# Value maxima and their sum behind the first normalised rows, one low half on GpSimd, keys split before the second statistics

## The chip, the cores and the metric

The program runs on all eight NeuronCores of one Trainium2 chip. Each core takes two of the sixteen batches and works alone; the weights are copied to each. The metric is the device time in microseconds (us) of the slowest core.

## The reference

`B, C, N = 16, 256, 2048`; the context `ctx` has 512 columns.

```python
u = layernorm(x)                                  # over N
q, k, v = Wq @ u, Wk @ ctx, Wv @ ctx              # per batch
att = softmax(q.T @ k / sqrt(C))                  # over the 512 context columns
x = x + Wskip @ u + (att @ v.T).T
y = layernorm(x)
x = x + y @ W.T + bias + SCALE * sum_n lora_weights[n] * (y @ A[n].T) @ B[n].T
```

## The kernel before

Rows of `x` lie on partitions: each of the two batches of a core is two tiles of 128 rows by 2048 columns. Batch and 512-column block make eight attention steps `s`; after them come the feed-forward products, which fill the rest of the span. Every product in fp16 is made of three passes (`three_passes`, L872 to L874): operands are split into a high and a low fp16 half, so each split costs one instruction of ScalarE (the high half, `..._hi`) and one of VectorE or GpSimd (the low half, `..._lo`, a subtraction). A split needs a power-of-two scale, made from the largest magnitude of the whole matrix. VectorE takes row maxima (L525), TensorE spreads them over the partitions with a matmul against a matrix of ones (`whole_sum`, L895), and VectorE makes the scale from what that wrote (`power_of_two`, L529 to L536, called by `keys_scale` and `values_scale`).

Each engine carries out its list in the order in which the code is written, and waits at semaphores in it. No planner stands between. The lists around the change, for step 0:

- TensorE: `keys(0)`, `values(0)`, the keys' `whole_sum`, `keys(1)`, `values(1)` (L881, L888; `values(1)` waits for `k_lo`), the values' `whole_sum` into bank 1, then `energies(0)`: four tiles `t` of six matmuls each, into banks 0 to 3. Then for each tile a transpose of the probabilities (L1028), the skip product `skip(0)`, `energies(1)` and the attention product.
- VectorE: statistics of `x` (L608), the deviation, `first_normalise` (L633), the keys' low halves (L553), the low halves of the first normalised rows (`first_normalised_lo`, L638), maxima of the skip weights and of the values (`values_max`), `values_scale`, the next rows (`normalise(1)`, L659), the values' low halves (L553), then `softmax(0)`: `negated_max` (L664, L666), `skip_lo(0)`, `probabilities` (L671, L673).
- ScalarE: high halves (L278 keys, L394 first rows, L282 skip weights, L284 values, L321 later rows), copies out of banks (L290, L295), exponentials (L326).
- GpSimd: low halves of the normalised rows from step 1 on (L475).

`energies(0)` waits for `xn_lo` (both low halves of step 0), for `k_lo`, and before tile 1 for `v_scaled`, since the sum stands in bank 1 until VectorE has read it.

Of the kernel before, what the change touches and what calls it, by code (L numbers as in the profile page):

```python
# [26 lines left out]
ALU = mybir.AluOpType  # L27
# [8 lines left out]
def xattn_ffn(nc, x, ctx_, wq, wk, wvT, wskipT, lora_aT, lora_bT, lora_w, wT, bias, out):  # L36
# [14 lines left out]
    with ExitStack() as stack:  # L51
# [3 lines left out]
        def sem(name):  # L55
            return stack.enter_context(nc.semaphore(name))
# [108 lines left out]
        sqrt_done = sem("sqrt_done")  # L165
        wsk_hi, wsk_lo = sem("wsk_hi"), sem("wsk_lo")
        bn_done, mv_done, veps_done, rstd_done = (sem(n) for n in ("bn_done", "mv_done", "veps_done", "rstd_done"))
        xn_done, xn_hi, xn_lo = sem("xn_done"), sem("xn_hi"), sem("xn_lo")
        e_done, max_done, nmax_done = sem("e_done"), sem("max_done"), sem("nmax_done")
        exp_done, rinv_done, prob_done = sem("exp_done"), sem("rinv_done"), sem("prob_done")  # L170
        t_done, pT_hi, pT_lo = sem("t_done"), sem("pT_hi"), sem("pT_lo")
# [283 lines left out]
        @block.gpsimd  # L455
        def _(pool):
            pool.memset(ident[:], 0.0).then_inc(ident_zero, 1)
            pool.wait_ge(ident_zero, 1)
            pool.affine_select(out=ident[:], in_=ident[:], compare_op=ALU.not_equal, fill=1.0, base=0,
                               pattern=[[-1, P]], channel_multiplier=1).then_inc(ident_ok, 1)  # L460
            pool.memset(minus_half[:], -0.5).then_inc(half_ok, 1)
            pool.wait_ge(half_ok, 1)

            def inverse_deviation():
                pool.wait_ge(veps_done, CT + 1)
                pool.tensor_tensor(rstd[:, 1, :], veps[:], minus_half[:], ALU.pow).then_inc(rstd_done, 1)

            def inverse_deviation2(b):
                pool.wait_ge(veps2_done, b + 1)
                pool.tensor_tensor(rstd2[:, b, :], veps2[:, b, :], minus_half[:], ALU.pow).then_inc(rstd2_done, 1)  # L470

            def normalised_lo(s):
                for t in range(CT):
                    pool.wait_ge(xn_hi, CT * s + t + 1)
                    pool.tensor_tensor(xn[:, s % 2, 1, t, :], xn32[:, t, :], xn[:, s % 2, 0, t, :],  # L475
                                       ALU.subtract).then_inc(xn_lo, 1)

            def add_bias(rt):
                rows = xb[:, rt // CT, rt % CT, :]
                pool.tensor_tensor(rows, rows, bias_sb, ALU.add).then_inc(biased, 1)  # L480

            def difference(lo, raw, hi, ready, n, done):
                pool.wait_ge(ready, n)
                pool.tensor_tensor(lo, raw, hi, ALU.subtract).then_inc(done, 1)  # L484

            normalised_lo(1)

            for s in range(S):
                if s == 4:
                    inverse_deviation2(0)  # L490
                if s + 2 < S:
                    normalised_lo(s + 2)
                if s == 1:
                    inverse_deviation()
                if s == 2:
                    difference(kk[1][:, 1].rearrange("p t m -> p (t m)"), k_raw,
                               kk[1][:, 0].rearrange("p t m -> p (t m)"), k_hi, CT + 1, k_lo)
                    difference(b_split[:, 1, :], b_raw, b_split[:, 0, :], b_hi, 1, b_lo)
                if s == 3:
                    difference(vT[1][:, 1].rearrange("p t c -> p (t c)"), v_raw,  # L500
                               vT[1][:, 0].rearrange("p t c -> p (t c)"), v_hi, 3, v_lo)
                    difference(a_split[:, 1, :], a_raw, a_split[:, 0, :], a_hi, 1, a_lo)
                if 4 <= s < 4 + WC:
                    c = s - 4
                    difference(w_part_of(0, c, 1), w_chunk(c), w_part_of(0, c, 0), w_hi, c + 1, w_lo)

            inverse_deviation2(1)
            pool.wait_ge(yn_done, RT)
            pool.wait_ge(bias_in, 16)
            for rt in range(RT):  # L510
                add_bias(rt)
# [3 lines left out]
        def _(dve):  # L515
# [44 lines left out]
                chain(last)  # L560
                dve.tensor_scalar(k0_rows, k_part[:, 0:1], k_part[:, 1:2], None, ALU.max).then_inc(k_max, 1)

            def values_max():
                dve.wait_ge(wsk_in, 16)
                row_max(wsk_rows, wsk_raw)
                dve.wait_ge(v_done, 1)
                for t in range(2):
                    last = row_max(v_part[:, t:t + 1], bank[6 + t][:, :])
                chain(last)
                chain(dve.tensor_scalar(v1_max, v_part[:, 0:1], v_part[:, 1:2], XS / PS, ALU.max, ALU.mult))  # L570
                dve.tensor_scalar(v0_rows, v1_max, wsk_rows, None, ALU.max).then_inc(v_max, 1)
# [61 lines left out]
                dve.tensor_scalar(xn32[:, t, :], xb[:, 0, t, cols(0)], mv[:, 0, t, 0:1], rstd[:, 0, t:t + 1],  # L633
                                  ALU.subtract, ALU.mult).then_inc(xn_done, 1)

            def first_normalised_lo(t):
                dve.wait_ge(xn_hi, t + 1)
                dve.tensor_tensor(xn[:, 0, 1, t, :], xn32[:, t, :], xn[:, 0, 0, t, :], ALU.subtract).then_inc(xn_lo, 1)  # L638

            def second_stats(t):  # L640
                dve.wait_ge(x_in[1][t], 16)
# [10 lines left out]
            def normalise(s):  # L652

                b, j = divmod(s, STEPS)
                if b:
                    dve.wait_ge(rstd_done, 1)
                dve.wait_ge(xn_lo, CT * s)
                for t in range(CT):
                    dve.tensor_scalar(xn32[:, t, :], xb[:, b, t, cols(j)], mv[:, b, t, 0:1], rstd[:, b, t:t + 1],  # L659
                                      ALU.subtract, ALU.mult).then_inc(xn_done, 1)  # L660
# [99 lines left out]
            keys_scale(0, bank[0][:, 0:1])  # L760
            first_inverse(0)
            first_normalise(0)
            first_stats(1)
            first_keys_lo()
            first_normalised_lo(0)
            first_stats(2)
            first_stats(3)
            first_variance(1)
            first_inverse(1)
            first_normalise(1)  # L770
            values_max()
            first_normalised_lo(1)
            dve.wait_ge(v_all, 1)
            values_scale(0, bank[1][:, 0:1])
            normalise(1)
            first_values_lo()
            softmax(0, lambda: skip_lo(0))
# [92 lines left out]
        def _(pe):  # L870
# [59 lines left out]

            def energies(s):
                b = s // STEPS
                pe.wait_ge(xn_lo, CT * (s + 1))
                pe.wait_ge(k_lo, b + 1)
                for t in range(NT):
                    if s:
                        pe.wait_ge(pT_lo, NT * (s - 1) + t + 1)
                    elif t == 1:
                        pe.wait_ge(v_scaled, 1)
                    elif t == 2:  # L940
                        pe.wait_ge(k_out, CT)
                    for k in range(CT):
                        mm = three_passes(ebank[t][:, :],
                                          [xn[:, s % 2, q, k, t * P:(t + 1) * P] for q in range(2)],
                                          [kk[b][:, q, k, :] for q in range(2)], k == 0, k == CT - 1)
                    mm.then_inc(e_done, 1)
# [68 lines left out]
            keys(1)  # L1015
            pe.wait_ge(k_lo, 1)
            values(1)
            pe.wait_ge(v_max, 1)
            whole_sum(bank[1][:, 0:1], v0_rows).then_inc(v_all, 1)
            energies(0)  # L1020
            pe.wait_ge(ident_ok, 1)

# [112 lines left out]
```

## Time and profile before

| | us |
|---|---|
| median of 3 runs | 362.86 (361.94 to 363.50) |
| the profiled execution | 362.29 |
| span of its slowest core (core 5) | 360.4 |
| spans of the other cores | 356.6 to 358.9 |
| TensorE busy on core 5 | 340.6 (95%) |
| VectorE busy | 225.4 (63%) |
| GpSimd busy | 65.2 (18%) |

A span runs from a core's first to its last instruction; the 1.9 us between 360.4 and 362.29 lie outside it. The granted clock of TensorE is a share: 1.00 is its 2.4 GHz level, 0.50 its 1.2 GHz level, and a value between them is a slice that holds some of both. A row's busy time can overlap the next row's, so that distances from start to start are what the engine needs per instruction.

### The profile page before, as it was taken

To read this page: it belongs to the slowest core of one execution; us is meant where nothing else is said; L and a number is where in the kernel's file an instruction comes from. 1 tells how busy PE (TensorE), PEld (TensorE's weight loads), DVE (VectorE), ACT (ScalarE), POOL (GpSimd) and SP (SyncE) were. 2 spreads that over 40 slices of the span, in tenths; PEclk is the share of its full clock that TensorE was granted. 3 is DMA by queue.
4 is the path that set the end of the run, shared out by engine and by line. 5 is a ranking of instruction groups with operands and counts; after the bars stand their busy time and mean duration, and the time that the engine had idled before them with its cause. 6 is when DMAs were issued, how large, how long until landed. Compare 5 with 4: busy or idle time off the path is not lost.

```text
span 360.4 us, 4152 instructions; the slowest of 8 cores (356.6 to 360.4 us)
## 1 busy us (share of the span) xinstructions
PE 340.6 (95%) x1668; PEld 172.1 (48%) x1668; DVE 225.4 (63%) x396; ACT 133.3 (37%) x188; POOL 65.2 (18%) x36
## 2 busy tenths in 40 slices
PE   6986899979899989999999999999999999999995
PEld 2453445535344545567465644444444444444442
DVE  0298998979798897995934294944729356310101
ACT  1036665497975759683031260005200061000000
POOL 0001120204445172245008910000000000000000
PEclk9698999999999999999999999999999999999999
DMA  7989600000000030313220036510636201000000
GB/s 196 309 306 348 240 0 3 0 0 0 3 0 2 0 116 0 118 25 110 100 95 23 3 123 226 185 50 0 235 116 177 87 0 58 31 0 29 31 29 29
DMA packets 7058, 30.67 MB, mean 85 GB/s; under 512 B 896, under 2 KB 1152, under 8 KB 4224
## 3 DMA queue, kind: packets, MB, share of 16 engines
q1 hardware_dynamic: 6896, 30.15, 24.7%
q10 hardware_dynamic: 144, 0.26, 0.3%
q8 instruction: 13, 0.21, 0.3%
q14 instruction: 5, 0.04, 0.0%
HBM read 26.21 MB, written 4.19 MB: 84 GB/s over the span
## 4 chain that ended last, share of the span: by engine, by line
PE 71%; DVE 18%; ACT 7%; DMA 2%; issue 1%; DVEq 0%
PE bank L872 22%; PE bank L874 22%; PE bank L873 22%; DVE rowmax L664 3%; DVE arena L782 3%; ACT w_split L331 2%; DVE stats L608 2%; PE bank L954 2%; DVE prob L673 2%; PE bank L881 2%; DMA yT_store<-in_wq 2%; DVE xn L659 2%; PE bank L1028 1%; DVE stats L698 1%; DVE scalars L525 1%; DVE nmax L666 1%
## 5 line engine op out<-in xcount | busy, mean ns | idle before, releaser
L872 PE MATMUL bank<-arena 128*128 128x512 f16 x128 | 49.3, 385 | 4.4 <-DVE arena L782 4.1
L874 PE MATMUL bank<-arena 128*128 128x512 f16 x128 | 49.2, 385 | 0.0
L873 PE MATMUL bank<-arena 128*128 128x512 f16 x128 | 49.0, 383 | 0.0
L873 PE MATMUL bank<-arena,yT_store 128*128 128x512 f16 x128 | 48.5, 379 | 0.0
L874 PE MATMUL bank<-arena,yT_store 128*128 128x512 f16 x128 | 48.5, 379 | 0.0
L874 PE MATMUL bank<-w_split,yT_store 128*128 128x512 f16 x128 | 48.5, 379 | 0.0
L873 PE MATMUL bank<-w_split,yT_store 128*128 128x512 f16 x128 | 48.5, 379 | 0.0
L872 PE MATMUL bank<-arena,yT_store 128*128 128x512 f16 x128 | 48.5, 379 | 0.0
L872 PE MATMUL bank<-w_split,yT_store 128*128 128x512 f16 x128 | 48.5, 379 | 0.0
L326 ACT ACTIVATE prob<-bank,nmax,scalars 128x512 f32<-128x512 f32 x32 | 24.9, 777 | 23.0 <-DVE nmax L666 23.0
L751 DVE SCALAR_TENSOR_TENSOR xb<-bank,scalars,xb 128x512 f32<-128x512 f32 x16 | 12.0, 751 | 30.3 <-PE bank L874 30.0
L743 DVE SCALAR_TENSOR_TENSOR xb<-bank,scalars,xb 128x512 f32<-128x512 f32 x16 | 11.9, 746 | 28.7 <-PE bank L874 28.7
L369 ACT ACTIVATE arena<-w_raw,scalars 128x2048 f16<-128x2048 f32 x8 | 15.4, 1991 | 39.1 <-DVE scalars L727 39.1
L475 POOL TENSOR_TENSOR arena<-xn,arena 128x512 f16<-128x512 f32 x14 | 15.9, 1156 | 73.0 <-ACT arena L321 73.0
L720 DVE TENSOR_REDUCE scalars<-w_raw 128x1 f32<-128x2048 f32 x12 | 27.4, 2283 | 0.8 <-DMA w_raw<-in_wT 0.6
L782 DVE TENSOR_TENSOR arena<-bank,arena 128x512 f16<-128x512 f32 x32 | 19.9, 683 | 10.1 <-ACT arena L412 10.1
L553 DVE SCALAR_TENSOR_TENSOR arena<-w_raw,scalars,arena 128x2048 f16<-128x2048 f32 x8 | 20.2, 2523 | 4.1 <-ACT arena L369 4.1
L872 PEld LDWEIGHTS bank<-arena 128*128 128x128 f16 x128 | 12.6, 99 | 20.8 <-issue 7.2
L484 POOL TENSOR_TENSOR w_split<-w_raw,w_split 128x2048 f16<-128x2048 f32 x4 | 16.3, 4073 | 31.2 <-ACT w_split L366 31.2
L664 DVE TENSOR_REDUCE rowmax<-bank 128x1 f32<-128x512 f32 x32 | 21.8, 681 | 0.2 <-PE bank L874 0.2
L480 POOL TENSOR_TENSOR xb<-xb,yn 128x2048 f32<-128x2048 f32 x4 | 17.9, 4516 | 20.4 <-DMA yn<-in_bias 20.4
L369 ACT ACTIVATE w_split<-w_raw,scalars 128x2048 f16<-128x2048 f32 x4 | 7.7, 1990 | 34.4 <-DVE scalars L727 34.4
(142 smaller groups left out, 526.1 us busy)
## 6 DMA issues: line engine op xcount, KB each, us to landing
w_raw<-in_wT SPq DMA_DIRECT2D x16, 1024.0 KB, 5.5
out_x<-xb SPq DMA_DIRECT2D x16, 256.0 KB, 4.0
xb<-in_x SPq DMA_DIRECT2D x3, 1024.0 KB, 17.5
yT_store<-in_ctx SPq DMA_DIRECT2D x2, 512.0 KB, 7.9
yT_store<-in_lora_aT SPq DMA_DIRECT2D x1, 1024.0 KB, 23.1
yn<-in_lora_bT SPq DMA_DIRECT2D x1, 1024.0 KB, 24.2
yn<-in_bias SPq DMA_DIRECT2D x1, 1024.0 KB, 4.6
xb<-in_x SPq DMA_DIRECT2D x1, 512.0 KB, 11.6
```

The lines of the kernel that those rows point to most:

```text
L326: act.activation(prob[:, t, :], ebank[t][:, :], ACT.Exp, bias=nmax[:, t:t + 1], scale=escale[s // STEPS], accum_out=rsum[:, t:t + 1]).then ...
L369: act.activation(w_part_of(q, c, 0), w_chunk(c), ACT.Copy, scale=w_sc[q % 2].scale).then_inc(w_hi, 1)
L475: pool.tensor_tensor(xn[:, s % 2, 1, t, :], xn32[:, t, :], xn[:, s % 2, 0, t, :], ALU.subtract).then_inc(xn_lo, 1)
L480: pool.tensor_tensor(rows, rows, bias_sb, ALU.add).then_inc(biased, 1)
L484: pool.tensor_tensor(lo, raw, hi, ALU.subtract).then_inc(done, 1)
L553: return dve.scalar_tensor_tensor(out=lo, in0=raw, scalar=scale, in1=hi, op0=ALU.mult, op1=ALU.subtract)
L664: dve.tensor_reduce(rowmax[:, t:t + 1], ebank[t][:, :], AX_X, ALU.max).then_inc(max_done, 1)
L720: chain(dve.tensor_reduce(w_part[:, c:c + 1], w_chunk(c), AX_X, ALU.max, apply_absolute_value=True))
L782: dve.tensor_tensor(pT[:, 1, :, t * P:(t + 1) * P], ebank[t][:, :].rearrange("p (m n) -> p m n", m=MT), pT[:, 0, :, t * P:(t + 1) * P], AL ...
L872: pe.matmul(dst, lhs[0], rhs[0], start=first, stop=False)
L873: pe.matmul(dst, lhs[0], rhs[1], start=False, stop=False)
L874: return pe.matmul(dst, lhs[1], rhs[0], start=False, stop=last)
```

## The change

On VectorE the two `first_keys_lo` now stand ahead of `first_stats(1)`; the low half of the first tile of normalised rows is no longer there but on GpSimd; `values_max` is cut in two, with the maximum of the skip weights (`skip_max`) ahead of the remaining `first_normalised_lo` and the two maxima of the values behind it. On TensorE the values' `whole_sum` moves from before `energies(0)` to between its tiles 1 and 2, into bank 3; tile 3 waits for `v_scaled` in place of tile 1. The second low half has a semaphore of its own (`xn_lo0`), so waits on `xn_lo` count one less.

```diff
@@ gpsimd
+            def first_normalised_lo():
+                pool.wait_ge(xn_hi, 1)
+                pool.tensor_tensor(xn[:, 0, 1, 0, :], xn32[:, 0, :], xn[:, 0, 0, 0, :], ALU.subtract).then_inc(xn_lo, 1)
...
+            first_normalised_lo()
             normalised_lo(1)
@@ vector
-            def values_max():
+            def skip_max():
                 dve.wait_ge(wsk_in, 16)
                 row_max(wsk_rows, wsk_raw)
+
+            def values_max():
                 dve.wait_ge(v_done, 1)
...
-            def first_normalised_lo(t):
-                dve.wait_ge(xn_hi, t + 1)
-                dve.tensor_tensor(xn[:, 0, 1, t, :], xn32[:, t, :], xn[:, 0, 0, t, :], ALU.subtract).then_inc(xn_lo, 1)
+            def first_normalised_lo():
+                dve.wait_ge(xn_hi, 2)
+                dve.tensor_tensor(xn[:, 0, 1, 1, :], xn32[:, 1, :], xn[:, 0, 0, 1, :], ALU.subtract).then_inc(xn_lo0, 1)
...
             first_normalise(0)
+            first_keys_lo()
             first_stats(1)
-            first_keys_lo()
-            first_normalised_lo(0)
             first_stats(2)
             first_stats(3)
             first_variance(1)
             first_inverse(1)
             first_normalise(1)
+            skip_max()
+            first_normalised_lo()
             values_max()
-            first_normalised_lo(1)
             dve.wait_ge(v_all, 1)
-            values_scale(0, bank[1][:, 0:1])
+            values_scale(0, bank[3][:, 0:1])
@@ tensor, energies(s)
-                pe.wait_ge(xn_lo, CT * (s + 1))
+                pe.wait_ge(xn_lo, CT * s + 1)
+                pe.wait_ge(xn_lo0, 1)
...
-                    elif t == 1:
-                        pe.wait_ge(v_scaled, 1)
                     elif t == 2:
                         pe.wait_ge(k_out, CT)
+                        pe.wait_ge(v_max, 1)
+                        whole_sum(bank[3][:, 0:1], v0_rows).then_inc(v_all, 1)
+                    elif t == 3:
+                        pe.wait_ge(v_scaled, 1)
...
-            pe.wait_ge(v_max, 1)
-            whole_sum(bank[1][:, 0:1], v0_rows).then_inc(v_all, 1)
             energies(0)
```

VectorE from the second `first_normalise` to the read of the values' sum, before (`xn_hi` is ScalarE's high half, `v_all` the sum that TensorE wrote):

```order
L633 TENSOR_SCALAR xn<-xb,mv,rstd 128x512 [waits dve_chain]
L525 TENSOR_REDUCE scalars<-yT_store 128x1 [waits wsk_in]
L525 TENSOR_REDUCE scalars<-bank 128x1 [waits v_done]
L525 TENSOR_REDUCE scalars<-bank 128x1
L570 TENSOR_SCALAR scalars<-scalars 128x1 [waits dve_chain]
L571 TENSOR_SCALAR scalars<-scalars 128x1 [waits dve_chain]
L638 TENSOR_TENSOR arena<-xn,arena 128x512 [waits xn_hi]
L529 TENSOR_SCALAR scalars<-bank 128x1 [waits v_all]
```

The same place of VectorE in the changed kernel:

```order
L640 TENSOR_SCALAR xn<-xb,mv,rstd 128x512 [waits dve_chain]
L530 TENSOR_REDUCE scalars<-yT_store 128x1 [waits wsk_in]
L645 TENSOR_TENSOR arena<-xn,arena 128x512 [waits xn_hi]
L530 TENSOR_REDUCE scalars<-bank 128x1 [waits v_done]
L530 TENSOR_REDUCE scalars<-bank 128x1
L577 TENSOR_SCALAR scalars<-scalars 128x1 [waits dve_chain]
L578 TENSOR_SCALAR scalars<-scalars 128x1 [waits dve_chain]
L534 TENSOR_SCALAR scalars<-bank 128x1 [waits v_all]
```

The low half has moved ahead of the values' maxima, and nothing stands any more between the last of these and the read of the sum.

TensorE from the end of `values(1)` to the second tile of `energies(0)`, before:

```order
L888 MATMUL bank5<-yT_store 128x256 x4
L895 MATMUL bank1<-scalars,ones 128x1 [waits v_max]
L872 MATMUL bank0<-arena 128x512 [waits k_lo,xn_lo]
L873 MATMUL bank0<-arena 128x512
L874 MATMUL bank0<-arena 128x512
...
L872 MATMUL bank1<-arena 128x512 [waits v_scaled]
```

TensorE from the same point to the fourth tile in the changed kernel:

```order
L897 MATMUL bank5<-yT_store 128x256 x4
L881 MATMUL bank0<-arena 128x512 [waits k_lo,xn_lo0,xn_lo]
...
L881 MATMUL bank1<-arena 128x512
...
L904 MATMUL bank3<-scalars,ones 128x1 [waits v_max,k_out]
L881 MATMUL bank2<-arena 128x512
...
L881 MATMUL bank3<-arena 128x512 [waits v_scaled]
```

The sum has moved behind the twelve matmuls of the tiles 0 and 1.

## Rows read from the trace of the kernel before

**Rows 1.** Spans and mean granted clock of cores:
```profile
core 4: 358.2 us, clock 0.990
core 5: 360.4 us, clock 0.985
```

**Rows 2.** Timeline of VectorE, core 5: start, us, line, out<-in, count, [idle before]
```profile
28.18 0.55 DVE L633 TENSOR_SCALAR xn<-xb,mv,rstd 128x512 f32<-128x512 f32 x1
...
29.23 1.28 DVE L525 TENSOR_REDUCE scalars<-bank 128x1 f32<-128x512 f32 x2
...
30.93 0.68 DVE L638 TENSOR_TENSOR arena<-xn,arena 128x512 f16<-128x512 f32 x1
...
31.52 0.15 DVE L529 TENSOR_SCALAR scalars<-bank 128x1 f32<-128x1 f32 x1
...
35.00 0.68 DVE L664 TENSOR_REDUCE rowmax<-bank 128x1 f32<-128x512 f32 x1
...
38.71 0.48 DVE L673 TENSOR_SCALAR prob<-prob,rinv 128x512 f32<-128x512 f32 x1
```

**Rows 3.** The same timeline for TensorE and ScalarE, core 5:
```profile
20.81 1.26 ACT L278 ACTIVATE arena<-bank,scalars 128x512 f16<-128x512 f32 x2 [0.44 <-DVE scalars L544]
...
24.73 3.72 PE L888 MATMUL bank<-yT_store 128*128 128x256 f32 x16 [1.34 <-DVE arena L553]
...
28.76 0.63 ACT L394 ACTIVATE arena<-xn 128x512 f16<-128x512 f32 x1 [1.56 <-DVE xn L633]
...
31.06 0.38 PE L895 MATMUL bank<-scalars,ones 128*128 128x1 f32 x2 [2.61 <-DVE scalars L571]
...
31.66 0.39 PE L872 MATMUL bank<-arena 128*128 128x512 f16 x1 [0.22 <-DVE arena L638]
...
39.34 0.63 PE L1028 MATMUL bank<-ident,prob 128*128 128x128 f32 x4 [0.64 <-DVE prob L673]
...
40.69 1.85 PE L1028 MATMUL bank<-ident,prob 128*128 128x128 f32 x12 [0.72 <-DVE prob L673]
```

**Rows 4.** The chain that ended last, core 5: start, us on the chain, what
```profile
22.18 1.20 DVE stats L608 x2
...
24.68 0.60 DVE arena L638
...
34.40 0.43 PE bank L873
...
42.53 0.21 PE bank L872
...
55.52 0.75 DVE xb L691
```

**Rows 5.** Slices of core 4: TensorE busy, (matmuls), granted clock, DMA share, GB/s
```profile
37.00:38.00 1.00, 1.00 (x6) 0.73 0.93 352
...
40.00:41.00 1.00, 1.00 (x4) 0.56 0.79 287
```

**Rows 6.** VectorE's timeline on core 4:
```profile
34.99 0.49 DVE L673 TENSOR_SCALAR prob<-prob,rinv 128x512 f32<-128x512 f32 x1
...
53.25 0.75 DVE L691 SCALAR_TENSOR_TENSOR xb<-bank,scalars,xb 128x512 f32<-128x512 f32 x1 [1.66 <-PE bank L874]
```

**Rows 7.** VectorE's timeline on core 7:
```profile
31.12 0.68 DVE L664 TENSOR_REDUCE rowmax<-bank 128x1 f32<-128x512 f32 x1
...
34.78 0.49 DVE L673 TENSOR_SCALAR prob<-prob,rinv 128x512 f32<-128x512 f32 x1
```

**Rows 8.** TensorE's timeline on core 7:
```profile
35.41 1.05 PE L1028 MATMUL bank<-ident,prob 128*128 128x128 f32 x4 [2.27 <-DVE prob L673]
36.76 2.54 PE L1028 MATMUL bank<-ident,prob 128*128 128x128 f32 x12 [0.30 <-DVE prob L673]
```

**Rows 9.** Slices of core 7, columns as in rows 5:
```profile
35.00:36.00 1.00, 0.59 (x3) 0.73 1.07 344
...
38.00:39.00 1.00, 1.00 (x7) 0.56 1.00 344
```

More of the change, by code:

```diff
@@ L167, in xattn_ffn @@
         bn_done, mv_done, veps_done, rstd_done = (sem(n) for n in ("bn_done", "mv_done", "veps_done", "rstd_done"))
-        xn_done, xn_hi, xn_lo = sem("xn_done"), sem("xn_hi"), sem("xn_lo")
+        xn_done, xn_hi, xn_lo, xn_lo0 = sem("xn_done"), sem("xn_hi"), sem("xn_lo"), sem("xn_lo0")
         e_done, max_done, nmax_done = sem("e_done"), sem("max_done"), sem("nmax_done")
@@ L656, in normalise @@
                     dve.wait_ge(rstd_done, 1)
-                dve.wait_ge(xn_lo, CT * s)
+                dve.wait_ge(xn_lo, CT * s - 1)
+                if s == 1:
+                    dve.wait_ge(xn_lo0, 1)
                 for t in range(CT):
```

## The prediction

> **What bounds the kernel now.** I read the spans first. Core 5 sets the time with 360.4 us [rows 1]. Then the chain that ended last: around the change it runs almost wholly on VectorE, from the statistics at 22.18 us to the softmax of step 0, and goes over to TensorE with the transposes; from 42.53 us TensorE's matmuls follow one another until the attention product of step 0 lets VectorE start its addition at 55.52 us [rows 4]. On core 5 the span ends 360.4 - 55.52 = 304.9 us after that addition starts; on core 4, 358.2 - 53.25 = 304.9 us after [rows 1, 4, 6]. Two cores that come to this point 2.3 us apart have the same rest, so whatever is lost or won before it passes to the end one for one. The question is only when that addition starts.
>
> Within the stretch, VectorE at 31.52 us reads the values' sum [rows 2]. Behind that read, in its order, stand the scale, the next normalised rows, the values' low halves and only then the first row maximum of the softmax, at 35.00 us: 3.48 us of work that has to follow the sum. TensorE had the sum's matmul at 31.06 us, with nothing ahead of it (it had been idle for 2.61 us), and its result was back in 0.46 us [rows 2, 3]; VectorE spent that time on the second low half, from 30.93 us. So the sum's way over TensorE is hidden now, and the time at which it comes back governs the softmax. The first energy matmuls, at 31.66 us, do not: the softmax came to them 3.3 us later.
>
> **The change part by part.** *Low half on GpSimd.* VectorE loses one instruction of 0.60 us on the chain [rows 4], and all behind it comes 0.60 us earlier. GpSimd's list holds nothing else there; the rows are normalised by 22.18 us [rows 4] and its low half is needed at 29.57 (below), so it would have to take several us to be late. Price: nothing.
>
> *Keys split first.* ScalarE ends the keys' high halves at 20.81 + 1.26 = 22.07 us, and VectorE gets there at 22.18 [rows 3, 4]: no wait, or 0.1 at most. The statistics that it passes move back by as much as the split takes and forward by the 0.60. `k_lo` comes 1.20 us earlier, so `values(1)`, which waited 1.34 us for it, starts at 24.73 - 1.20 = 23.53 and is through at 27.25 us. That is worth nothing by itself: ScalarE copies its banks later.
>
> *Low half ahead of the value maxima.* The second normalisation comes at 28.18 - 0.60 = 27.58 us and ScalarE's high half ends at 28.76 + 0.63 - 0.60 = 28.79 us [rows 2, 3]. VectorE fills the time with the skip maximum, waits some 0.1 us and begins the low half at about 28.84. From there TensorE's energies follow by 31.66 - 30.93 = 0.73 us, at 29.57 us: 2.1 us earlier than before. The maxima of the values start at 28.84 + 0.60 = 29.44, and their result is ready after 31.06 - 29.23 = 1.83 us, at 31.27 us, 0.2 us later than before.
>
> *The sum between tiles 1 and 2.* This is the term that decides. TensorE takes its list in order, so the sum waits for the twelve matmuls of tiles 0 and 1. At the full clock one takes 0.21 to 0.22 us [rows 4], twelve 2.6 us: the sum gets its turn at 29.57 + 2.6 = 32.2 us, 0.9 us after its input was ready, and VectorE reads it 0.46 us later, at 32.62 us. VectorE has nothing between 31.27 and 32.62 us, because everything that could fill the time (normalisation, values' low halves, softmax) is queued behind this read. Against 31.52 us that is +1.10. At half clock a matmul takes 0.43 us [rows 4] and twelve 5.1 us: the read would come at 35.1 us, +3.6.
>
> *The softmax.* It then starts 3.48 us after the read. Its second tile had to wait for TensorE on core 5; without that wait it takes from the first maximum to the first probabilities 34.78 - 31.12 = 3.66 us on core 7, against 38.71 - 35.00 = 3.71 [rows 2, 7]. Gain 0.05. So the transposes come 1.05 us later: first tile 39.34 + 1.05 = 40.4, second 40.69 + 1.05 = 41.7 us [rows 3].
>
> *The clock.* TensorE is now done with the energies early: tiles 2 and 3 behind the sum take another 2.6 us, to about 35.2 us, and then it has nothing until 40.4 us. That idle time of 5.2 us was 0.64 us before [rows 3]. On core 7 the energies also ended early and TensorE stood idle for 2.27 us ahead of the first transposes; its clock then went down to the 1.2 GHz level, and four transposes took 1.05 us in place of 0.63 [rows 3, 8, 9]. On core 4 the same happened: the granted clock was below 1.00 from the 37th to the 41st us, at 0.73, 0.50, 0.50 and 0.56 (the first and the last slice stand in [rows 5]); that is 1.71 us of full-rate work lost. From its first probabilities to the addition core 4 took 53.25 - 34.99 = 18.26 us, core 5, whose matmuls then ran at the full rate, took 55.52 - 38.71 = 16.81 [rows 2, 4, 6]: the price of that stretch was 1.45 us. In the changed kernel the idle time is longer than on either core, so I expect the clock down from the first transposes on, with nothing of the loss falling into waits: I take the whole of the 1.71, 1.7 us. Bounds: 0 if the clock holds, which core 7 speaks against; 3.4 us if it stays down for twice core 4's loss.
>
> How long the clock stays down depends on whether transposes help to raise it. On core 7 nothing but transposes ran from 35.41 to 39.3 us, and the clock came back within the slice from 38 to 39 us [rows 8, 9]. The Trainium skill ("TensorE: Matmul & The Clock Gate", Part 4: PE-mode transpose) says that transposes do not count as work in this respect; by that rule the clock would only come back behind the skip products, and the term would be near 3.4 us. The trace does not agree with it.
>
> **The sum.** +1.05 (sum late) + 1.7 (clock) = +2.75 us. On the profiled execution that is 362.29 + 2.75 = 365.0 us. That execution lies 0.57 us under the median of the runs; since the terms hold for any run, I add them to the median: 362.86 + 2.75 = 365.6 us.
>
> **The rivals.** *The clock is already down for the first two energy tiles.* TensorE is idle from 27.25 to 29.57 us, 2.3 us, where it was 2.61 us before, and then the clock fell: in the chain the matmuls of 34.40 us take 0.43 us [rows 3, 4]. Idle times of 2.3 us and of core 7's 2.27 us are alike. Against it: `values(1)` now joins the keys without its gap of 1.34 us, and a fall that comes only after some of the twelve matmuls costs less than the full 2.5 us. With about 1.8 us more, 362.86 + 2.75 + 1.8 = 367.4 us. Chance 0.25. With the transposes unable to raise the clock, as the rule above has it, it would be 362.86 + 1.05 + 3.4 = 367.3 us; chance 0.05.
>
> *The clock holds in front of the transposes.* Then only the late sum is left: 362.86 + 1.05 = 363.9 us, within half a per cent of no change. For it: one of eight cores could be lucky; against it, the slowest core counts and 5.2 us idle is over twice what brought it down on core 7. Chance 0.15.
>
> *Not slower: the sum is not held up.* If TensorE had the twelve matmuls behind it when the maxima are ready, at 31.27 us, VectorE would read at 31.73, and with the 0.05 the softmax would be 0.16 us late; were the energies to start yet earlier, nothing more could be won than the lead that VectorE has. The deciding point is whether the sum's turn comes before or after 31.27 us; for that the energies would have to start 0.9 us before 29.57, and the low half that releases them cannot. With the clock held too this gives about 363.0, and, should the lead of 0.60 us be kept whole, 362.3 us. Chance 0.05.
>
> **Chances and range.** The forecast has 0.5. About 0.5% (1.8 us) is what a measurement of this kernel can tell from no change: 361.05 to 364.67 us. Faster: 0.02, the far end of the last rival. Same: 0.15 + 0.03 and a part of the forecast in which core 4's price falls short, 0.05: 0.23. Slower: 0.75. The range leaves out a tenth on each side: from 363.5, just under the late sum alone, to 368.3 us, where both clock terms come near their full size (362.86 + 1.05 + 1.9 + 2.5).
>
> **What would show it.** In the changed trace: the second low half ahead of the maxima, energies some 2 us earlier relative to the second normalisation; the read of the sum 4.4 us after that normalisation's old place, with over 1 us of VectorE idle ahead of it, released by TensorE; TensorE idle for about 5 us ahead of the first transposes; a granted clock near 0.50 in the transposes and the skip product; the addition 2 to 4 us later than before, and 304.9 us from there to the end. If VectorE does not wait at the sum, the main term is wrong; if the clock stays at 1.00 behind the idle time, the second is.

## The result and the profile after

The runs of the changed kernel have a median of 365.93 us, those of the kernel before 362.6 us: a ratio of 1.0086, with a 95% interval of [1.0056, 1.0116], about +3.1 us. Runs that a disturbance lengthened, and in profiled executions cores (0 and 1 of the changed kernel, 389.8 and 389.9 us where the other six took 360.8 to 362.6 us, and 2 and 3 of e5), are left out of all times and means here. The rows below are those of cores 4 and 7.

VectorE's timeline on core 4 of the changed kernel, as in [rows 2]; line numbers are some ten higher than before:

```profile
27.23 0.55 DVE L640 TENSOR_SCALAR xn<-xb,mv,rstd 128x512 f32<-128x512 f32 x1
...
28.48 0.69 DVE L645 TENSOR_TENSOR arena<-xn,arena 128x512 f16<-128x512 f32 x1
29.08 1.28 DVE L530 TENSOR_REDUCE scalars<-bank 128x1 f32<-128x512 f32 x2
...
32.17 0.16 DVE L534 TENSOR_SCALAR scalars<-bank 128x1 f32<-128x1 f32 x1 [1.31 <-PE bank L904]
...
34.33 1.41 DVE L558 SCALAR_TENSOR_TENSOR arena<-bank,scalars,arena 128x512 f16<-128x512 f32 x2 [0.45 <-ACT arena L284]
35.65 0.68 DVE L673 TENSOR_REDUCE rowmax<-bank 128x1 f32<-128x512 f32 x1
...
37.35 0.93 DVE L558 SCALAR_TENSOR_TENSOR wsk<-yT_store,scalars,wsk 128x512 f16<-128x512 f32 x1
...
39.23 0.48 DVE L682 TENSOR_SCALAR prob<-prob,rinv 128x512 f32<-128x512 f32 x1
...
57.65 0.75 DVE L700 SCALAR_TENSOR_TENSOR xb<-bank,scalars,xb 128x512 f32<-128x512 f32 x1 [1.66 <-PE bank L883]
```

The low half (28.48) now stands ahead of the maxima (29.08), and VectorE stands still for 1.31 us at the read of the sum (32.17), released by TensorE. Before, the read came without a wait, 3.34 us after the second normalisation [rows 2]; now 4.94 us after it. TensorE's timeline on the same core, as in [rows 3]:

```profile
29.27 0.38 PE L881 MATMUL bank<-arena 128*128 128x512 f16 x1 [2.34 <-issue]
...
31.86 0.28 PE L904 MATMUL bank<-scalars,ones 128*128 128x1 f32 x2
...
34.37 0.38 PE L883 MATMUL bank<-arena 128*128 128x512 f16 x1
39.86 1.08 PE L1038 MATMUL bank<-ident,prob 128*128 128x128 f32 x4 [5.12 <-DVE prob L682]
41.21 2.82 PE L1038 MATMUL bank<-ident,prob 128*128 128x128 f32 x12 [0.27 <-DVE prob L682]
43.83 0.64 PE L881 MATMUL bank<-arena,wsk 128*128 128x512 f16 x1
44.25 0.64 PE L882 MATMUL bank<-arena,wsk 128*128 128x512 f16 x1
44.68 0.62 PE L883 MATMUL bank<-arena,wsk 128*128 128x512 f16 x1
45.11 0.41 PE L881 MATMUL bank<-arena,wsk 128*128 128x512 f16 x1
```

The sum (31.86) stands behind the twelve matmuls that began at 29.27; the energies end at 34.75, and the first transposes come after 5.12 idle us, where it was 0.64 [rows 3]. The first four take 1.08 us in place of 0.63. The slices of core 4 show why (granted clock third from the end, as the last columns of [rows 5] with the shares of all engines ahead of it):

```profile
38.00:39.00 1.00, 0.00 (x0) 0.00 (x0) 0.96 (x3) 0.34 (x2) 0.00 (x0) 0.67 1.00 352
39.00:40.00 1.00, 0.14 (x1) 0.17 (x2) 0.96 (x4) 0.84 (x2) 0.00 (x0) 0.50 1.03 336
...
44.00:45.00 1.00, 1.00 (x4) 0.30 (x2) 0.84 (x2) 0.60 (x1) 0.00 (x0) 0.50 0.00 0
45.00:46.00 1.00, 1.00 (x5) 0.43 (x4) 1.00 (x3) 0.00 (x0) 0.00 (x0) 0.92 0.00 0
```

Behind the idle time the clock is at the 1.2 GHz level for all sixteen transposes and the first three skip products. All eight cores have the same idle time (5.12 or 5.13 us) and half the clock through every transpose. On three of them (0, 2 and 7) the clock was already down in the first energies. Core 7's slices and its read of the sum:

```profile
26.00:27.00 1.00, 1.00 (x5) 0.38 (x4) 0.96 (x3) 0.99 (x4) 0.00 (x0) 0.78 0.94 328
...
29.00:30.00 1.00, 1.00 (x4) 0.48 (x2) 0.00 (x0) 0.00 (x0) 0.00 (x0) 0.51 1.11 360
```

```profile
23.69 0.55 DVE L640 TENSOR_SCALAR xn<-xb,mv,rstd 128x512 f32<-128x512 f32 x1
...
30.32 0.16 DVE L534 TENSOR_SCALAR scalars<-bank 128x1 f32<-128x1 f32 x1 [2.99 <-PE bank L904]
```

There the read comes 6.63 us after the second normalisation, 1.69 later than on core 4.

Core 4's span is 362.6 us, so 304.95 us follow the start of its addition at 57.65, as before. What changed on it lies ahead of that, in a stretch that can be cut at marks which every kernel has. In us, core 5 of before (its first normalisation starts at 21.63) against core 4 of after (21.29), and the mean of the whole stretch over the cores:

| from ... to | before | after | change |
|---|---|---|---|
| first to second normalisation | 6.55 | 5.94 | -0.61 |
| second normalisation to the read of the sum | 3.34 | 4.94 | +1.60 |
| read to the first row maximum | 3.48 | 3.48 | 0 |
| row maximum to the first probabilities | 3.71 | 3.58 | -0.13 |
| probabilities to the addition | 16.81 | 18.42 | +1.61 |
| sum of the rows | 33.89 | 36.36 | +2.47 |
| mean (8 cores before, 6 after) | 34.29 | 36.94 | +2.65 |

### The profile page after: what moved, and what is told of

Its sections match the earlier page's. It is cut to its first block, busy times and chain, and to the rows that moved or that the text cites. A ratio compares the mean times of both kernels' runs of the same rounds, so it can differ in the third digit from the quotient of the medians.

```text
span 389.8 us, 4161 instructions; the slowest of 8 cores (360.8 to 389.9 us)
## 1 busy us (share of the span) xinstructions
PE 367.0 (94%) x1668; PEld 182.3 (47%) x1668; DVE 230.0 (59%) x395; ACT 134.3 (34%) x188; POOL 66.4 (17%) x37
## 4 chain that ended last, share of the span: by engine, by line
PE 82%; DVE 10%; DMA 3%; ACT 2%; issue 2%; SPq 0%; DVEq 0%
PE bank L881 26%; PE bank L882 25%; PE bank L883 25%; DMA xb<-in_x 3%; PE bank L1038 2%; PE bank L966 2%; ACT w_split L331 1%; DVE wsk L558 1%; DVE rowmax L673 1%; DVE stats L615 1%; DVE arena L791 1%; PE bank L897 1%; DVE arena L558 1%; DVE scalars L530 1%; DVE yn L719 1%
## 5 line engine op out<-in xcount | busy, mean ns | idle before, releaser
L881 PE MATMUL bank<-arena 128*128 128x512 f16 x128 | 53.8, 421 | 5.2 <-DVE arena L791 2.8
L882 PE MATMUL bank<-arena 128*128 128x512 f16 x128 | 53.8, 421 | 0.0
L883 PE MATMUL bank<-arena 128*128 128x512 f16 x128 | 53.7, 419 | 0.0
L881 PE MATMUL bank<-w_split,yT_store 128*128 128x512 f16 x128 | 51.4, 401 | 0.0
L882 PE MATMUL bank<-w_split,yT_store 128*128 128x512 f16 x128 | 51.4, 401 | 0.0
L883 PE MATMUL bank<-w_split,yT_store 128*128 128x512 f16 x128 | 51.3, 401 | 0.0
L881 PEld LDWEIGHTS bank<-arena 128*128 128x128 f16 x128 | 13.6, 106 | 24.0 <-issue 19.1
L1038 PE MATMUL bank<-ident,prob 128*128 128x128 f32 x128 | 19.4, 313 | 5.4 <-DVE prob L682 5.4
L883 PEld LDWEIGHTS bank<-arena 128*128 128x128 f16 x128 | 13.5, 106 | 18.4 <-issue 13.1
```

The lines of the kernel that those rows point to most:

```text
L881: pe.matmul(dst, lhs[0], rhs[0], start=first, stop=False)
L882: pe.matmul(dst, lhs[0], rhs[1], start=False, stop=False)
L883: return pe.matmul(dst, lhs[1], rhs[0], start=False, stop=last)
L1038: mm = pe.transpose(ebank[t][:, m * P:(m + 1) * P], prob[:, t, m * P:(m + 1) * P], ident[:])
```

## Experiments

The theory: the loss has two parts, the sum's wait behind twelve matmuls (about 1 us) and the half clock behind TensorE's new idle time (about 1.6). Its rivals: that the first part is only the maxima's later place, and that the second comes from something other than the idle time. "Path" is the mean over the cores of the stretch above, from the first normalisation to the addition (34.29 before, 36.94 after). The ratios, with their 95% intervals, are to the kernel before, timed in the same series. The slowest core's time also holds the time at which that core starts the stretch, which lies between 17.3 and 22.8 us in all these profiles, whatever the kernel; the path is free of that.

**e1: the sum back in front of the energies** (from the changed kernel).

```diff
-                        pe.wait_ge(v_max, 1)
-                        whole_sum(bank[3][:, 0:1], v0_rows).then_inc(v_all, 1)
...
+            pe.wait_ge(k_out, CT)
+            pe.wait_ge(v_max, 1)
+            whole_sum(bank[3][:, 0:1], v0_rows).then_inc(v_all, 1)
             energies(0)
```

> The changed kernel with one thing undone: the values' sum is back in front of the energies on TensorE (still into bank 3); everything that was moved on VectorE and GpSimd stays moved. Theory (late sum, then a half clock behind the long idle time): the read of the sum comes about 4.1 us after the second normalisation (4.94 in the changed kernel on cores whose clock held there), the energies start behind the sum and so end close to the first probabilities, the clock holds in the transposes, and the way from the first probabilities to the last addition of step 0 goes back from 18.4 to about 16.8 us. Time about 0.2 to 0.5 us over the kernel before, some 2.5 us under the changed one. Rival (what was moved on VectorE and GpSimd costs the time): still about 3 us over the kernel before.

TensorE's timeline on core 0 of this kernel:

```profile
29.58 0.35 PE L904 MATMUL bank<-scalars,ones 128*128 128x1 f32 x2 [4.08 <-DVE scalars L578]
...
37.67 0.63 PE L1039 MATMUL bank<-ident,prob 128*128 128x128 f32 x4 [0.85 <-DVE prob L682]
```

The sum starts as soon as its input is there, the idle time ahead of the transposes is 0.85, and they take 0.63 us again. The read comes 4.16 us after the normalisation on most cores, the addition 16.81 us after the first probabilities on all. Path 34.17: the loss in the transposes is gone, and of the read's 1.60 us 0.82 is left, which the maxima's later place explains; the 0.60 won ahead of it pays for most of that. The clock falls in this kernel too, but in the energies, where on most cores nothing waits for TensorE yet; a slice of core 0 (columns as above):

```profile
31.00:32.00 1.00, 1.00 (x4) 0.43 (x3) 0.67 (x2) 1.00 (x3) 0.00 (x0) 0.50 0.99 344
```

It does so on all eight cores here and on seven of eight in the kernel before, so a fall of the clock is not new: what the change did was to bring one to a place where it costs time. By the path this kernel should be level with the one before; the timed ratio was 1.0046 [1.0019, 1.0073], and the mean span over all cores and runs 0.7 us longer (358.95 against 358.29). The surplus has no place in the stretch and is not settled. In the profiled execution there is one behind it: from the end of VectorE's last instruction to the end of the span cores 4 and 5 took 3.99 and 3.85 us, the others 2.8 to 3.0.

**e2: the sum behind tile 0 instead of tile 1.** It waits for six matmuls in place of twelve.

```diff
-                    elif t == 2:
+                    elif t == 1:
                         pe.wait_ge(k_out, CT)
```

> The changed kernel with the sum one tile earlier on TensorE: behind the six matmuls of tile 0 in place of the twelve of tiles 0 and 1. Theory: the sum's turn comes at about the time at which the maxima are ready, the read comes 4.1 us after the second normalisation, so the term of the late sum (1.0 us) all but goes; TensorE still idles over 4 us ahead of the transposes, so the clock still falls and 18.4 us from the first probabilities to the last addition stay. Time about 0.9 us under the changed kernel, 2 us over the kernel before. Rival (the place of the sum does not matter, only the clock does): no difference from the changed kernel.

TensorE on core 0:

```profile
27.38 0.35 PE L904 MATMUL bank<-scalars,ones 128*128 128x1 f32 x2 [0.29 <-DVE scalars L578]
...
35.46 1.08 PE L1038 MATMUL bank<-ident,prob 128*128 128x128 f32 x4 [3.83 <-DVE prob L682]
```

The sum now waits for its input (0.29 us), not for the matmuls; the read comes at 4.17, as in e1, on six cores. So 0.77 of the read's 1.60 us is TensorE's order and the other 0.83 the maxima's place: the rival that the first part is only the maxima's place explains half of it. The clock loss stays (17.61 to 19.07 us to the addition, idle time 3.83 on core 0). Path 36.05, ratio 1.0032 [1.0001, 1.0062].

**e3: the next normalised rows ahead of the read**, to use VectorE's wait.

```diff
+            normalise(1)
             dve.wait_ge(v_all, 1)
             values_scale(0, bank[3][:, 0:1])
-            normalise(1)
```

> The changed kernel with the normalisation of the next rows (two instructions, 1.0 us) ahead of the wait for the sum on VectorE, where it was behind it. Theory: VectorE's idle time of 1.3 us at the sum is filled, the first row maximum of the softmax follows the read by 2.5 us in place of 3.5, and the time falls by about 0.9 us under the changed kernel, to 2 us over the kernel before; TensorE's idle time ahead of the transposes becomes 4.1 us and the clock still falls there. Rival (VectorE's wait is covered by something else on the way to the transposes): no difference from the changed kernel.

VectorE on core 5:

```profile
28.59 0.16 DVE L534 TENSOR_SCALAR scalars<-bank 128x1 f32<-128x1 f32 x1 [0.40 <-PE bank L904]
...
30.75 1.41 DVE L558 SCALAR_TENSOR_TENSOR arena<-bank,scalars,arena 128x512 f16<-128x512 f32 x2 [1.37 <-ACT arena L284]
32.07 0.68 DVE L673 TENSOR_REDUCE rowmax<-bank 128x1 f32<-128x512 f32 x1
```

This missed: path 36.89 (36.94), ratio 1.0051 [1.0025, 1.0077]. The wait at the sum shrank from 1.31 to 0.40, and the wait for the values' low halves grew from 0.45 to 1.37. The maximum still comes 3.48 us after the read. What fills the middle of this time is ScalarE, behind the scale; its rows on core 4 of the changed kernel:

```profile
33.00 0.72 ACT L282 ACTIVATE wsk<-yT_store,scalars 128x512 f16<-128x512 f32 x1 [2.07 <-DVE scalars L555]
33.63 1.25 ACT L284 ACTIVATE arena<-bank,scalars 128x512 f16<-128x512 f32 x2
```

First the skip weights' high half, then the values' two; VectorE's low halves follow each, and the softmax stands behind them. That opened the question that e7 to e9 answer: what is it worth to take them from there?

**e4: TensorE kept busy behind the energies** with twenty matmuls on zeros into a free bank.

```diff
             energies(0)
             pe.wait_ge(ident_ok, 1)
+            pe.wait_ge(v_out, 1)
+            for _ in range(20):
+                pe.matmul(bank[4][:, :], warm[:, 0:P], warm[:, :], start=True, stop=True)
```

> The changed kernel with twenty matmuls more on TensorE behind the energies of step 0, on zeros, into a bank that the skip product overwrites: 20 x 0.216 = 4.3 of the 5.1 us in which TensorE is idle ahead of the transposes. Theory: the granted clock stays at 1.00 through the transposes and the skip product, four transposes take 0.63 us in place of 1.09, the way from the first probabilities to the last addition falls from 18.4 to 16.8 us, and the time falls by about 1.6 us, to 1.0 to 1.4 us over the kernel before: the late sum alone. Rival (the clock does not matter there, the whole loss is the late sum): no difference from the changed kernel, or slower where the added matmuls hold the transposes up.

TensorE's timeline on core 2, and two of its slices:

```profile
31.40 4.48 PE L1034 MATMUL bank<-warm 128*128 128x512 f16 x20
36.61 0.66 PE L1041 MATMUL bank<-ident,prob 128*128 128x128 f32 x4 [0.73 <-DVE prob L682]
```

```profile
37.00:38.00 1.00, 0.26 (x3) 0.02 (x1) 0.93 (x5) 0.56 (x1) 0.00 (x0) 1.00 1.01 377
38.00:39.00 1.00, 0.95 (x7) 0.78 (x8) 0.93 (x4) 1.00 (x4) 0.00 (x0) 1.00 0.94 328
```

The clock stays at 1.00, and the addition follows the first probabilities by 16.81 or 16.82 us on all eight cores, as on six of eight cores before. Nothing else was changed, so the 1.3 to 2.0 us of the changed kernel there are the idle time's doing. Three cores again lost 1.35 to 1.68 us in the energies, which these matmuls do not reach. Path 35.36, ratio 1.0048 [1.0005, 1.009].

**e5: the same, and eight zero matmuls in front of the energies.**

```diff
             values(1)
+            for _ in range(8):
+                pe.matmul(bank[1][:, :], warm[:, 0:P], warm[:, :], start=True, stop=True)
             energies(0)
```

> The changed kernel with TensorE kept at work on zeros in both of its idle times: eight matmuls more between the values of the second batch and the energies (into bank 1, which tile 1 overwrites) and twenty between the energies and the transposes. Theory: no core loses its clock in the energies, so the read of the sum comes 4.94 us after the second normalisation on all cores (it was 6.3 to 6.6 on three of eight of the changed kernel) and the way from the first probabilities to the last addition is 16.8 us on all; what is left is the late sum, 1.0 us over the kernel before. Rival (the clock falls whatever runs on zeros, or the first idle time does not matter): cores with 6.5 us remain, and the time stays where the filling of the second idle time alone put it.

The read now comes 4.93 to 4.95 us after the normalisation on all eight cores: the fall in the energies, too, needs the idle time ahead of them. Path 34.77 over the other six, ratio 1.002 [0.9986, 1.0054]. What is left is the late sum: 0.88 us over core 5 of the kernel before (33.89). Over that kernel's mean it is only 0.48, since three of its cores lost time to the clock themselves (34.54 to 35.46).

**e6: only the two harmless parts**, on the kernel before: the first low half on GpSimd, and the keys split ahead of the second statistics.

```diff
             first_normalise(0)
+            first_keys_lo()
             first_stats(1)
-            first_keys_lo()
-            first_normalised_lo(0)
             first_stats(2)
```

> The kernel before with only two parts of the change: the first low half on GpSimd and the keys split ahead of the second statistics. The value maxima stay ahead of the second low half, the sum stays ahead of the energies. Theory: these two parts are worth the 0.60 us that VectorE no longer spends, and cost nothing: the second normalisation comes 0.6 us earlier behind the first, the read 3.34 us after it as before, 16.8 us from the first probabilities to the addition, time 0.6 us under the kernel before. Rival (GpSimd's copy or the split moved ahead costs time): at or over the kernel before.

e6b is the same kernel, timed again.

> The same kernel as the one with only the low half on GpSimd and the keys split first, timed again, since its runs left no undisturbed comparison. Its trace showed the second normalisation 5.94 us behind the first in place of 6.55, the read 3.34 us after it as before, and 16.8 us from the first probabilities to the addition. Theory: 0.6 us under the kernel before. Rival (the two parts cost time elsewhere): at or over the kernel before.

First to second normalisation 5.94 or 5.95 us on every core, all else as before: path 33.58, 0.71 shorter. The ratio, 0.9995 [0.9966, 1.0024], cannot tell so small a gain from none; the mean span over all cores and runs is 357.63 against 358.20, 0.6 shorter.

**e7: values' halves out of the softmax's way.** From the changed kernel with e2 and e3: ScalarE makes the values' high halves ahead of the third exponential, VectorE the low halves behind those of the first transposes.

```diff
-            first_values_hi()
             normalised_hi(1)
-            exponentials(0)
+            first_values_hi()                     # skip weights only
+            exponentials(0, first_values_hi2)     # values, ahead of t == 2
...
-            first_values_lo()
             softmax(0, lambda: skip_lo(0))
...
+                if s == 0:
+                    first_values_lo()             # behind pT_lo
```

> A version meant to keep what the change won: the changed kernel with the sum behind tile 0, the next rows normalised ahead of the wait for the sum, and the values' split moved out of the way of the first softmax: on ScalarE the next rows' high halves first, then the skip weights, and the values' high halves between the second and the third exponential; on VectorE the values' low halves behind those of the first transposes. Theory: the first row maximum follows the read by about 0.8 us in place of 3.5, so the first transposes come about 2 us earlier than in the kernel before; TensorE's idle time ahead of them shrinks under 2 us and its clock holds on most cores; time 1.5 to 2 us under the kernel before. Rival (the values' low halves come too late for the attention product, or the softmax meets the energies): the gain is given back at the attention product, time about that of the kernel before.

TensorE on core 0:

```profile
34.47 0.63 PE L1043 MATMUL bank<-ident,prob 128*128 128x128 f32 x4 [1.19 <-DVE prob L686]
35.82 2.56 PE L1043 MATMUL bank<-ident,prob 128*128 128x128 f32 x12 [0.72 <-DVE prob L686]
```

The row maximum comes 0.70 us after the read in place of 3.48. I had expected the clock to hold with so little idle time left. On five of eight cores, all with 1.2 us idle ahead of the transposes, it fell during them all the same (the first four still take 0.63 us here, the later twelve 2.56), and the addition came 18.2 to 18.4 us after the probabilities. The other three had lost it earlier, during the energies, which so ended later: 0.64 to 0.71 us idle, and the full clock in the transposes. Path 32.54, 1.75 under the kernel before; ratio 0.9969 [0.9943, 0.9995], about -1.1 us, less than the 1.5 to 2 expected.

**e8: e7 with eight zero matmuls ahead of the energies and six behind them.**

```diff
             values(1)
+            for _ in range(8):
+                pe.matmul(bank[1][:, :], warm[:, 0:P], warm[:, :], start=True, stop=True)
             energies(0)
             pe.wait_ge(ident_ok, 1)
+            pe.wait_ge(v_out, 1)
+            for _ in range(6):
+                pe.matmul(bank[4][:, :], warm[:, 0:P], warm[:, :], start=True, stop=True)
```

> The version with the values' split later, with eight matmuls on zeros ahead of the energies and six behind them. Theory: where the clock still falls on some cores without them, it now holds on all; time equal to that version or up to 0.5 us under it, 2 us under the kernel before. Rival: the added matmuls stand in the way of the transposes, time over that version.

TensorE, then VectorE, on core 0:

```profile
23.02 1.89 PE L1036 MATMUL bank<-warm 128*128 128x512 f16 x8
...
31.36 1.46 PE L1041 MATMUL bank<-warm 128*128 128x512 f16 x6
32.66 0.62 PE L1048 MATMUL bank<-ident,prob 128*128 128x128 f32 x4
```

```profile
23.48 0.55 DVE L644 TENSOR_SCALAR xn<-xb,mv,rstd 128x512 f32<-128x512 f32 x1
...
28.64 0.68 DVE L677 TENSOR_REDUCE rowmax<-bank 128x1 f32<-128x512 f32 x1
...
32.08 0.49 DVE L686 TENSOR_SCALAR prob<-prob,rinv 128x512 f32<-128x512 f32 x1
...
48.90 0.75 DVE L704 SCALAR_TENSOR_TENSOR xb<-bank,scalars,xb 128x512 f32<-128x512 f32 x1 [0.23 <-PE bank L888]
```

The row maximum follows the second normalisation by 5.16 us (8.42 in the changed kernel, 6.82 before), and the addition the probabilities by 16.82. Path 31.35 to 31.37 on all eight cores. Median 358.32 us, ratio **0.9915 [0.9877, 0.9952]**, 3.1 us under the kernel before and so more than the 2 us expected: on the five cores that lost the clock in e7 the filling alone takes 1.4 to 1.6 us off the path.

**e9: what the early energies are worth.** e6 with the values' halves moved as in e7 and zero matmuls as in e8, so that the sum and the maxima stand where they stood before the change.

```diff
             values(1)
+            for _ in range(8):
+                pe.matmul(bank[1][:, :], warm[:, 0:P], warm[:, :], start=True, stop=True)
             pe.wait_ge(v_max, 1)
             whole_sum(bank[1][:, 0:1], v0_rows).then_inc(v_all, 1)
```

> The fastest version so far without the part of the change that is under suspicion: low half on GpSimd and keys split first, but the value maxima ahead of the second low half and the sum ahead of the energies, as in the kernel before; with the values' split later and the matmuls on zeros (eight ahead of the sum, six behind the energies). Theory (moving the energies ahead of the sum wins nothing, the gain of that version is the values' split): the first row maximum 5.0 to 5.1 us after the second normalisation in both, time the same within 0.5 us, 2.5 to 3 us under the kernel before. Rival (the early energies are worth something once the sum no longer waits): 0.5 us or more over that version.

VectorE on core 0, a slice of that core, and the same slice of core 2:

```profile
29.80 0.69 DVE L675 TENSOR_REDUCE rowmax<-bank 128x1 f32<-128x512 f32 x1 [0.53 <-PE bank L885]
...
32.23 0.69 DVE L675 TENSOR_REDUCE rowmax<-bank 128x1 f32<-128x512 f32 x1 [1.48 <-PE bank L885]
```

```profile
30.00:31.00 1.00, 1.00 (x4) 0.44 (x3) 0.71 (x2) 0.37 (x2) 1.00 (x2) 0.50 0.98 344
```

```profile
30.00:31.00 1.00, 1.00 (x6) 0.49 (x5) 0.94 (x3) 0.57 (x3) 1.00 (x2) 1.00 0.99 344
```

Path 33.00 against e8's 31.36, ratio 0.9992 [0.996, 1.0025], mean span over all cores and runs 356.49 against 355.17 (358.20 for the kernel before): the time expected, 2.5 to 3 us under the kernel before, was missed. The difference of 1.64 is not the order alone. TensorE stands idle for 1.46 us between the eight matmuls on zeros and the sum, and on six of eight cores its clock then falls in the energies, as on core 0, where the softmax waits for TensorE for 0.53 and 1.48 us. On cores 2 and 6 the clock held, and their paths are 32.02: 0.66 over e8. Of this 0.35 is the softmax's wait for the second energy tile, and 0.34 a skip low half that takes 1.13 us in place of 0.79, for a reason that is open. The next rows' normalisation also stands behind the read here, as in the kernel before, but that is not where e9 loses: on these two cores the first row maximum comes 5.03 us after the second normalisation, in e8 5.16. So my theory, that the early energies win nothing, fell, but with the clock held the early energies are worth about 0.7 us at most; the other 1.3 of the six cores belong to the clock. A version with that idle time filled was not run.

## Why the prediction was right or wrong, point by point

The forecast was +2.75 us; the ratio gives about +3.1, the path +2.65.

*One for one to the end*: held for the work. From the start of the addition to the end of VectorE's last instruction 301.96 to 302.03 us pass on all eight cores before and on the six after. What follows is not as constant: 2.8 to 3.1 us before and on cores 4, 5 and 7 after, but 3.5 to 4.4 on cores 2, 3 and 6. So 304.95 to 305.05 us follow the addition on the former three and 305.5 to 306.4 on the latter. In the mean this adds 0.6 us that the path does not hold. e3, which has both losses, shows 2.8 to 3.0 on every core, so the losses do not bring it about; what does is open.

*Low half on GpSimd, keys first*: held. 0.60 us on every core; the rows on GpSimd were done at 23.81, 5.5 us before the energies that need them:

```profile
22.65 1.16 POOL L474 TENSOR_TENSOR arena<-xn,arena 128x512 f16<-128x512 f32 x1 [21.13 <-ACT arena L394]
```

*Low half ahead of the maxima*: held. The low half came 1.25 us after the second normalisation (1.26 worked out), the energies 2.04 (1.99).

*The sum between tiles 1 and 2*: right in mechanism, +1.00 net in place of +1.10. The sum's turn came 4.63 us after the normalisation (4.62 worked out), but its result was read 0.31 us later, not 0.46. The 0.46 came from a row in which VectorE was busy with its low half [rows 2], so it was an upper bound and not the time of the way.

*A step that failed at no cost to the sum*: "3.48 us of work that has to follow the sum". I counted the 3.48 us as VectorE's work in its own order, and the next rows' normalisation as something "that could fill the time". e3 put 1.0 us of it into the wait and won nothing: the middle of the stretch is held by ScalarE's high halves (0.72 + 1.25 us behind the scale), with VectorE waiting for them. Nor do the values have to come first: in e7 the maximum follows the read by 0.70 us. The forecast did not need the point, because the 3.48 us stayed as they were; a remedy built on it would have failed, as e3 did.

*The softmax*: -0.13 in place of -0.05.

*The clock*: fell on all eight cores, and at 1.61 us on core 4 the size met the 1.7. The working behind it did not hold, and this is the step of the sum that failed. I took core 4's 1.71 us whole, "with nothing of the loss falling into waits". On core 4 the first four transposes lost 0.45 us, the twelve 2.82 - 1.85 = 0.97, and three skip products some 0.64 (they start 0.42 to 0.43 us apart in place of 0.21): 2.06 in all. Of this 0.45 did fall into a wait, for the second tile's probabilities (0.27 us idle in place of 0.72 [rows 3]). Two errors cancelled, and that the term came out right is luck. On the other cores the term was 1.3 to 2.0 us; e4 shows that the idle time causes it.

On whether transposes help to raise the clock, I trusted core 7 of before. In the changed kernel, on all eight cores, the clock stayed at 0.50 through every transpose and rose 0.7 to 2.1 us after the skip products began. The Trainium skill's rule ("TensorE: Matmul & The Clock Gate", Part 4: PE-mode transpose), that transposes do not count, agrees with these eight; core 7 before, whose clock rose with nothing but transposes running, does not, nor does core 7 of e2, where it was back at 39.5 us and the first skip product came at 39.66. Which holds is left open. The 3.4 us that I put to the rule was too much in either case, as 2.06 is what sixteen transposes and three products lost.

*The rival "already down for the first two energy tiles"*: it happened, on three of eight cores, at 1.56 to 1.69 us (1.8 worked out). I gave it one chance for the whole kernel; the cores decide each for themselves, behind the same idle time (2.34 us on core 4, which kept its clock). e5 shows that filling that time ends it. *The clock holds* and *the sum is not held up* did not occur on any core.

## What to carry to other kernels

A short operation whose result another engine waits for costs, when it is put behind other work in an in-order queue, what is left of that work when its input is ready (here 1.0 us of twelve matmuls' 2.6, and nothing behind six); ask when its turn comes, not only when its input is ready. When work on the matmul engine moves earlier, see what idle time it leaves behind, and price the slow clock after it; a few matmuls on zeros there may cost nothing, as in e4 and e8. Before you call a stretch an engine's own work, see what its waits inside the stretch are for: a wait that is filled is worth nothing if the next one grows by as much.

## What the runs showed that I had not expected

- Matmuls on zeros kept the clock up as real ones do: twenty of them (4.48 us) held it at 1.00 where it had been 0.50 (e4), and eight and six made the path the same to 0.02 us on all eight cores (e8), where it ranged over 1.85 us in the changed kernel (36.36 to 38.21). The same eight with 1.46 us of idle time behind them did not (e9, six of eight cores).
- Idle times of 1.19 and 0.72 us around the first transposes were enough to lose the clock on five of eight cores (e7), while the changed kernel's core 4 kept it in the energies behind 2.34 us, and cores 0, 2 and 7 lost it behind the same 2.34.
- In e7 a core that lost the clock early did not lose it again: the three that fell in the energies are the three that kept it in the transposes, where the slower energies left 0.64 to 0.71 us of idle time in place of 1.2. Their paths of 31.87 and 32.26 us are the shortest of the eight. In the changed kernel, with 5.12 us of idle time there, cores 0, 2 and 7 lost it twice.
